# Attention on rows of x, the value weights behind it, and two sets of quarter-array products side by side

**Profile.** The page is one execution under the profiler, slowest core; times in us unless marked ns, Lnnn a source line. Parts: engine busy times, 40 slices in busy tenths (PEclk is TensorE's granted clock), DMA queues, the critical chain, the costliest instruction groups (busy, mean ns, idle before and its releaser), DMA issues.

```text
span 552.9 us, 25306 instructions; the slowest of 8 cores (543.4 to 552.9 us)
## 1 busy us (share of the span) xinstructions
PE 507.1 (92%) x10888; PEld 402.7 (73%) x10888; DVE 316.7 (57%) x711; ACT 322.2 (58%) x545; POOL 270.9 (49%) x428
## 2 busy tenths in 40 slices
PE   1899997999999999999999999999999999999422
PEld 1677776778877788777877788877887778877322
DVE  7334474555666655665566566665567666455541
ACT  1567765566666676666766667666666667664100
POOL 3315644554545555544544555554454555554510
PEclk9999998899999999999999999999999999999655
DMA  7920154355653555544555455544554432222333
GB/s 230 334 76 2 36 149 136 124 152 157 178 173 121 171 167 170 167 142 146 178 177 157 130 170 176 165 150 147 161 179 148 162 113 96 92 95 99 101 113 121
DMA packets 29438, 79.63 MB, mean 144 GB/s; under 512 B 5648, under 2 KB 5648, under 8 KB 29328
## 3 DMA queue, kind: packets, MB, share of 16 engines
q1 hardware_dynamic: 29184, 77.62, 44.7%
q10 hardware_dynamic: 144, 0.41, 0.3%
HBM read 33.96 MB, written 29.36 MB: 115 GB/s over the span
## 4 chain that ended last, share of the span: by engine, by line
PE 89%; issue 2%; SPq 2%; DVE 1%; POOL 1%; DMA 1%; DVEq 0%; POOLq 0%
PE ps_e L675 21%; PE ps_v L612 21%; PE ps_h L664 18%; PE ps_o L627 13%; PE ps_m L654 10%; SPq L247 2%; PE ps_m L646 2%; PE ps_m L639 2%; PE ps_m L647 1%; PE ps_m L640 1%; DVE res L535 1%; DMA att_bd<-att_t 1%; POOL att L312 1%; POOL cg L304 0%; DVE esum L495 0%
## 5 line engine op out<-in xcount | busy, mean ns | idle before, releaser
L372 ACT ACTIVATE hbd<-ps_h,h_bias,gscale 64x896 f32<-64x896 f32 x128 | 139.6, 1091 | 60.5 <-PE ps_h L664 58.8
L535 DVE SCALAR_TENSOR_TENSOR res<-ps_o,o_bias,xt 128x448 f32<-128x448 f32 x128 | 81.5, 678 | 149.8 <-PE ps_o L627 149.8
L675 PEld LDWEIGHTS ps_e<-xt,hbd 128*60 128x60 f32 x4096 | 117.8, 135 | 41.1 <-issue 41.1
L675 PE MATMUL ps_e<-xt,hbd 128*60 128x32 f32 x4096 | 124.9, 220 | 0.0
L612 PE MATMUL ps_v<-wts,xt 64*120 64x64 f32 x2048 | 121.7, 269 | 0.0
L612 PEld LDWEIGHTS ps_v<-wts,xt 64*120 64x120 f32 x2048 | 112.9, 182 | 3.9 <-issue 1.3
L304 POOL TENSOR_TENSOR cg<-cent,g_all 128x448 f32<-128x448 f32 x32 | 36.5, 1142 | 159.4 <-DVE cent L501 159.4
L664 PE MATMUL ps_h<-xt,wts 128*128 128x448 f32 x256 | 111.3, 558 | 0.0
L627 PE MATMUL ps_o<-att_bd,vs 56*64 56x56 f32 x4096 | 80.8, 231 | 27.7 <-DMA att_bd<-att_t 12.4
L627 PEld LDWEIGHTS ps_o<-att_bd,vs 56*64 56x64 f32 x4096 | 71.9, 144 | 33.5 <-DMA att_bd<-att_t 17.3
L381 ACT ACTIVATE vs<-ps_v 120x1024 f32<-120x1024 f32 x64 | 65.6, 1024 | 24.0 <-PE ps_v L612 24.0
(11 more groups left out here) (57 smaller groups left out, 441.4 us busy)
## 6 DMA issues: line engine op xcount, KB each, us to landing
xt<-in_x_t SPq DMA_DIRECT2D x64, 512.0 KB, 5.0
out_t<-res SPq DMA_DIRECT2D x64, 448.0 KB, 2.9
att_bd<-att_t SPq DMA_DIRECT2D x256, 56.0 KB
const<-in_consts ACTq DMA_DIRECT2D x1, 399.0 KB, 7.0
```

Source lines behind the costliest of these rows:

```text
L372: nc.scalar.activation(hbd[batch(b), q % 2, :, b, 0:ROWS].rearrange("p (y h) w -> p y h w", y=SIDES), ps_h[batch(b), :, 0:HALF].rearrange( ...
L535: nc.vector.scalar_tensor_tensor(out=res[:, q % RES_SLOTS].rearrange("p (i c w) -> p i c w", c=2, w=DATA)[:, :, c], in0=ps_o[:, c, 0:HALF] ...
L675: e = nc.tensor.matmul(ps_e[FOUR * c:FOUR * c + TALL, m * WIDE:(m + 1) * WIDE], hbd[:, q % 2, 2 * g + j].rearrange("p b w -> p (b w)")[:, ...
```

**Old kernel.**

| what | before |
|---|---|
| median time of 3 runs | 557.35 us |
| the profiled execution: its own time / span of its slowest core | 554.74 us / 552.9 us |
| matmuls (PE) busy | 507.1 us, 92% of the span |
| ScalarE (ACT) busy | 322.2 us, 58% |
| VectorE (DVE) busy | 316.7 us, 57% |
| GpSimd (POOL) busy | 270.9 us, 49% |
| DMA queue q1 | 77.62 MB, 44.7% of 16 engines |
| share of the chain of waits: energies, V, H, output, mixing | 21%, 21%, 18%, 13%, 10% |

**Task.**

```
g = group_norm(x, 32 groups of 2 embedding columns, statistics per batch entry)
q, k, v = g @ Wq.T + bq, g @ Wk.T + bk, g @ Wv.T + bv
energy  = q @ k.T                            # 14 x 14 for each batch entry and channel
energy1 = layer_norm(w_c @ energy) * ln_g + ln_b
att     = softmax(energy1 / 8)
out     = x + att @ v
```

**Modification.** V is no longer made. A second copy of x, with positions on the partitions and embedding columns along the free axis, is loaded for each pair (two transfers of 56 partitions x 4 KB), and the attention products read it in V's place; their result Z lies in ps_z with the two batch entries exchanged between the partition halves. ScalarE copies Z to SBUF one step later than the products, and then Wv, scaled by the norm, is applied to Z in four 64 x 64 products of 448 columns, which read and write opposite halves of the array. H, before two products with a 128 x 128 block-diagonal weight, is made by four 64 x 64 products on the diagonal, and the two sets are issued alternately. x is loaded without padding (56 columns a group, before 64, of which 56 were data). The output of a pair is made one step later. The group statistics are made twice, once for the exchanged halves.

```diff
+OWN, OTHER = 0, 1
+XS_SLOTS = 4
-O_LAG = 7
+Z_LAG = 7
+O_LAG = 8
...
-        aw = sb("aw", [P, P + EMB])
+        aw = sb("aw", [P, 2, EMB])
+        a_bd = sb("a_bd", [P, P])
-        wts = sb("wts", [P, W_SLOTS, P + EMB])
+        xs = sb("xs", [P, XS_SLOTS, SETS, BLOCKS, EMB])
+        a_wts = sb("a_wts", [P, W_SLOTS, EMB])
+        v_wts = sb("v_wts", [P, W_SLOTS, EMB])
+        zt = sb("zt", [P, 2, 2, HALF])
-        ps_v = psum("ps_v", [P, SETS, BLOCKS * EMB])
+        ps_z = psum("ps_z", [P, 2, 512])
...
# SyncE
+            def load_rows(q):
+                k = q % XS_SLOTS
+                after(sp, z_mm, q - XS_SLOTS + 1)
+                for c in range(2):
+                    sp.dma_start(xs[FOUR * c:FOUR * c + DATA, k].rearrange("p b i e -> p (b i e)"),
+                                 x_rows[q, c]).then_inc(xs_loaded[k], DMA)
...
-                after(sp, o_mm, UNIT * (u - BD_SLOTS + 1))
+                after(sp, z_mm, UNIT * (u - BD_SLOTS + 1))
...
+            for q in range(XS_SLOTS - 1):
+                load_rows(q)
             for q in STEPS:
                 o, u = q - O_LAG, (q - STATS_LEAD) // UNIT
+                if q - Z_LAG + XS_SLOTS - 1 >= XS_SLOTS - 1 and has(q - Z_LAG + XS_SLOTS - 1):
+                    load_rows(q - Z_LAG + XS_SLOTS - 1)
...
# ScalarE
-            def v_out(q):
-                act.wait_ge(v_mm, SETS * (q + 1))
-                after(act, o_mm, q - V_SLOTS + 1)
-                nc.scalar.activation(vs[0:V_ROWS, q % V_SLOTS].rearrange("p b i e -> p b (i e)"), ps_v[0:V_ROWS],
-                                     ACT.Copy).then_inc(vs_ready, 1)
+            def z_out(q):
+                act.wait_ge(z_mm, q + 1)
+                after(act, o_mm, SETS * (q - 1))
+                nc.scalar.activation(zt[:, q % 2], ps_z[:, :, 0:HALF], ACT.Copy).then_inc(zt_ready, 1)
...
-                nc.scalar.activation(wts[:, q % W_SLOTS], aw[:], ACT.Copy,
-                                     scale=gscale[:, k:k + 1]).then_inc(wts_ready, 1)
+                nc.scalar.activation(a_wts[:, q % W_SLOTS], aw[:, 0], ACT.Copy,
+                                     scale=gscale[:, OWN, k:k + 1]).then_inc(a_wts_ready, 1)
+            def scaled_v(q):
+                k = q % B_SLOTS
+                after(act, o_mm, SETS * (q - W_SLOTS + 1))
+                nc.scalar.activation(v_wts[:, q % W_SLOTS], aw[:, 1], ACT.Copy,
+                                     scale=gscale[:, OTHER, k:k + 1]).then_inc(v_wts_ready, 1)
...
# ScalarE's order in a step: energies_out(q-1), first_rsqrt, z_out(q-7), exponential, scaled_a(q+2),
# scaled_v(q-7), squares, h_out(q+1), mean_square(q+5)
...
# TensorE
-            def v_rows(q):
-                pe.wait_ge(wts_ready, q + 1)
-                pe.wait_ge(xt_loaded[q % X_SLOTS], fills(q))
-                after(pe, vs_ready, q)
-                for i in range(BLOCKS):
-                    for b in range(SETS):
-                        v = nc.tensor.matmul(ps_v[0:V_ROWS, b, i * EMB:(i + 1) * EMB],
-                                             columns(q, 2 * i * FOUR, V_ROWS)[batch(b)],
-                                             wts[batch(b), q % W_SLOTS, P:P + EMB], start=True, stop=True)
...
-            def outputs(q):
+            def attended(q):
                 u = q // UNIT
                 pe.wait_ge(att_moved[u % BD_SLOTS], moves(u))
-                pe.wait_ge(vs_ready, q + 1)
-                after(pe, res_ready, 2 * q)
+                pe.wait_ge(xs_loaded[q % XS_SLOTS], 2 * fills(q, XS_SLOTS))
+                after(pe, zt_ready, q)
                 for i in range(BLOCKS):
                     for c in range(2):
                         for b in range(SETS):
                             rows = slice(FOUR * c, FOUR * c + DATA)
-                            o = nc.tensor.matmul(ps_o[batch(b), c, i * DATA:(i + 1) * DATA],
-                                                 vs[rows, q % V_SLOTS, b, i],
+                            z = nc.tensor.matmul(ps_z[other(b), c, i * DATA:(i + 1) * DATA],
+                                                 xs[rows, q % XS_SLOTS, b, i],
                                                  att_bd[rows, u % BD_SLOTS, b, :, q % UNIT, i, 0:ROWS],
                                                  start=True, stop=True)
...
-                for j in range(SIDES):
-                    h = nc.tensor.matmul(ps_h[:, j, 0:HALF], wts[:, q % W_SLOTS, 0:P], data_columns(q, j),
-                                         start=True, stop=True)
-                h.then_inc(h_mm, 1)
+            def h_columns(q, b, j):
+                h = nc.tensor.matmul(ps_h[batch(b), j, 0:HALF], a_wts[batch(b), q % W_SLOTS],
+                                     columns(q, HALF * j, HALF)[batch(b)], start=True, stop=True)
+                if j == SIDES - 1:
+                    h.then_inc(h_mm, 1)
+            def outputs(q, b, c):
+                o = nc.tensor.matmul(ps_o[batch(b), c, 0:HALF], v_wts[other(b), q % W_SLOTS],
+                                     zt[other(b), q % 2, c], start=True, stop=True)
+                if c == 1:
+                    o.then_inc(o_mm, 1)
...
                             g, m = 2 * i + c, BLOCKS * j + i
-                            e = nc.tensor.matmul(ps_e[FOUR * c:FOUR * c + TALL, m * WIDE:(m + 1) * WIDE],
+                            e = nc.tensor.matmul(ps_e[FOUR * c:FOUR * c + TALL, m * ROWS:(m + 1) * ROWS],
                                                  hbd[:, q % 2, 2 * g + j].rearrange("p b w -> p (b w)")[:, 0:TALL],
-                                                 columns(q, g * FOUR + j * ROWS, WIDE), start=True, stop=True)
+                                                 columns(q, g * DATA + j * ROWS, ROWS), start=True, stop=True)
...
             for q in STEPS:
                 u = q // UNIT - 1
-                if has(q):
-                    v_rows(q)
-                if has(q - O_LAG):
-                    outputs(q - O_LAG)
+                if has(q - Z_LAG):
+                    attended(q - Z_LAG)
+                if has(q + 1):
+                    wait_for_h(q + 1)
+                if has(q - O_LAG):
+                    wait_for_outputs(q - O_LAG)
+                for j in range(SIDES):
+                    for b in range(SETS):
+                        if has(q + 1):
+                            h_columns(q + 1, b, j)
+                        if has(q - O_LAG):
+                            outputs(q - O_LAG, b, j)
                 if q % UNIT == 1 and has(q + 3):
                     group_means(q + 3)
                 if q % UNIT == 0 and has(q + 2):
                     bias_products(q + 2)
                 if q % UNIT == 0 and unit(u):
                     mixing(u)
-                if has(q + 1):
-                    h_columns(q + 1)
                 if has(q):
                     energies(q)
```

More of the change, by code:

```diff
@@ L37, with conv_preact_kernel @@
 LN_EPS = 1e-5
-def conv_preact_kernel(nc, x_t, consts, out_t, SEQ, EMB):
+def conv_preact_kernel(nc, x_t, x_rows, consts, out_t, SEQ, EMB):
     NP, _, COLS = x_t.shape
-    GROUPS = COLS // FOUR
     ROWS = PAIR * SEQ
     DATA = 2 * ROWS
+    GROUPS = COLS // DATA
     HALF = GROUPS // 2 * DATA
@@ L80, in conv_preact_kernel @@
         half_all = part["half"].rearrange("p (n s) -> p n s", s=PAIR)
-        minus_half = sb("minus_half", [P, GN_PAIRS])
+        minus_half = sb("minus_half", [P, 2, GN_PAIRS])
         three = sb("three", [P, NB])
@@ L86, in conv_preact_kernel @@
         res = sb("res", [P, RES_SLOTS, 2 * HALF])
-        wts = sb("wts", [P, W_SLOTS, P + EMB])
+        xs = sb("xs", [P, XS_SLOTS, SETS, BLOCKS, EMB])
+        a_wts = sb("a_wts", [P, W_SLOTS, EMB])
+        v_wts = sb("v_wts", [P, W_SLOTS, EMB])
+        zt = sb("zt", [P, 2, 2, HALF])
         hbd = sb("hbd", [P, 2, 2 * GROUPS, SETS, QUAD])
-        vs = sb("vs", [P, V_SLOTS, SETS, BLOCKS, EMB])
         stats = sb("stats", [P, 2, SIDES, 6])
         moments = sb("moments", [P, 2, GN_PAIRS, 2])
[L93 to L98, removed]
+        gnsq = sb("gnsq", [P, 2, GN_PAIRS])
+        gvar = sb("gvar", [P, 2, GN_PAIRS])
+        gve = sb("gve", [P, 2, GN_PAIRS])
+        gneg = sb("gneg", [P, 2, B_SLOTS])
+        gscale = sb("gscale", [P, 2, B_SLOTS])
         gshift = sb("gshift", [P, B_SLOTS])
@@ L132, in conv_preact_kernel @@
         at_small = NB * SEQ
-        group_moments = ps_m[:, at_small:at_small + 2 * GN_PAIRS].rearrange("p (n t) -> p n t", t=2)
-        at_bias = at_small + 2 * GN_PAIRS
+        at_bias = at_small + 4 * GN_PAIRS
+        group_moments = ps_m[:, at_small:at_bias].rearrange("p (o n t) -> p o n t", o=2, t=2)
         h_sums = ps_m[:, at_bias:at_bias + GN_PAIRS]
@@ L147, in conv_preact_kernel @@
         aggr_ready = sem("aggr_ready")
-        mean_sq_ready = sem("mean_sq_ready")
+        square_ready = sem("square_ready")
+        xs_loaded = [sem(f"xs_loaded{k}") for k in range(XS_SLOTS)]
         gm_mm = sem("gm_mm")
@@ L155, in conv_preact_kernel @@
```

(82 more changed lines are left out.)

34 lines of the change are left out of this document (13 added, 21 removed).

**Forecast.** TensorE was taken to bound the kernel: 11.74 us of work and 1.5 us of waits made 13.25 us a unit, 424 us in all; with 61 us start and drain 485 us, with longer drain 488 us, range 450 to 530.

**After the run.** Run time went up by 7.8%.

The changed kernel took 601.42 us (median of 4 runs, 596.15 to 604.38) against 562.23 us for the kernel before in the same comparison. The ratio is 1.078, with a 95% interval of 1.048 to 1.108: slower, where 488 us and "faster" were forecast. The medians take all four runs of each kernel, while the ratio takes only the two of each that had not fallen into a slower state. The profiled execution took 596.15 us, and the span of its slowest core is 594.3 us.

The account below looks back on a forecast made before the run.

Parts of the forecast that it names:

- V goes: 3.64 us a unit, all on the chain: On TensorE, dropping the V products frees 3.64 us a unit, all on the chain of waits, leaving 11.74 us of work.
- The eight quarter-array products cost what H costs today, 1.67 us: On TensorE, four H and four output products a pair overlap and together cost 1.67 us, as H alone did.
- the forecast's own way to the other side: Rival on TensorE: H and output quarters run two at a time, 3.3 us a pair, near 590 us; slower had 0.04.
- A wait of 1.3 us before H: TensorE waits 1.3 us before H, while ScalarE needs the centring, the squares and two H evictions after the mixing.
- The moves' wait and that wait overlap: 1.5 us for both: Eight attention moves hold the issuing queue 6.94 us a unit; their wait and the one before H overlap, together 1.5 us.
- The clock: TensorE's granted clock: the prediction gave it no term and no size.
- Two more row loads a pair go on that queue: Two more row loads a pair join the attention moves on the issuing queue; named without a time of their own.
- The forecast unit: One unit of two pairs on TensorE, forecast at 13.25 us against 15.38 us before.
- the time for start and drain: Time outside the thirty-two units: 61 us, taken over from the kernel before; a longer drain made 485 us into 488 us.

**Why the prediction was wrong.**

The main cause: the changed kernel is paced by a closed loop through the attention moves, and the waits in this loop bring half-clock stretches that lengthen it further: 16.25 us a unit on the mean, where 13.25 us were forecast and the kernel before took 15.40 us. The kernel before had this loop in a shorter form, about 12.7 us (an estimate from its trace: transpose 1.2, seven issues 6.0, the eighth from its issue to landing about 2.3 as at the end of its run, attention products 1.2, result to next transpose 2.0), so that TensorE's own work of 15.38 us a unit covered it. With the transpose put ahead of the output's result on VectorE, and the moves ahead of the store on SyncE, and nothing else changed, the kernel took 556.92 us in place of 601.42 us, level with the kernel before (ratio 0.996, 0.991 to 1.0015). With the row loads left out instead (a probe in which later pairs read the rows of earlier ones), it stayed at 596.26 us.

The steps of the forecast, one by one:

- *V goes: 3.64 us a unit, all on the chain.* Right as a reading of TensorE, whose work was forecast at 11.74 us a unit: where the waits were smallest (two more steps of lag and the row loads left out), it measured 12.16 us. V's time left TensorE, but it was also part of the cover under which the attention moves were issued and landed.
- *The eight quarter-array products cost what H costs today, 1.67 us.* Right. At full clock the 16 instructions of H and output, each recorded at 0.54 to 0.59 us, run from 302.19 to 303.93 us, 1.74 us, in the kernel with two more steps of lag and the row loads left out. So the forecast's own way to the other side, these products only two at a time and a time near 590 us, came near the measured time by luck; its mechanism did not occur. The Trainium skill, "TensorEngine Tiling (Array Packing)", Key Properties, says that different tiles can load weights and multiply in parallel; this trace agrees, with 1.74 us for the 16.
- *A wait of 1.3 us before H.* Right: 1.27 us once in most units, as soon as the larger wait was gone.
- *The moves' wait and that wait overlap: 1.5 us for both.* This is the step that failed. The overlap is right: the wait before H shows only in the five units from 100 to 480 us in which TensorE does not wait for the moves. But the wait for the moves was taken as a fixed remainder, and it belongs to a loop that sets the length of the unit; it came to 45.5 us from 100 to 480 us, up to 3.8 us at a time. The moves were priced as 6.94 us of a queue, and not followed on to what starts them. The transpose stands behind the result on VectorE, the result behind the output products, and these, with the H products between them, now stand behind the very attention products that the moves feed. That closes a loop: 1.2 us transpose, 5.6 to 6.5 us for the first seven issues, 2.1 to 4.3 us from the eighth issue to its landing, 1.2 to 2.0 us attention products, 1.7 to 3.4 us H and output, 2.0 us result, statistics and small steps until the next transpose: 15.27 us in one unit read piece by piece, 16.25 us on the mean, where 13.25 us were forecast.
- *The clock* was not in the sum, and this failed too. Before, TensorE had no pause over 0.5 us from 100 to 480 us and was granted 2.4 GHz; in the changed kernel it pauses up to 3.8 us for the moves and after most such pauses works at 1.2 GHz for some time (mean 0.82 to 0.93 from 100 to 480 us). Attention products behind such a pause took up to 1.98 us in place of 1.16 us. That work lies in the loop, so the pause lengthens it. Two units of the changed kernel kept the full clock throughout and lasted 14.54 and 14.76 us: longer than the forecast 13.25 us by the loop alone, but shorter than the old unit of 15.38 us. Of the 3.0 us by which the mean unit missed the forecast, about 1.4 us are then the loop at full clock, and about 1.6 us came with the lower clock and later landings (an estimate from these two units, in which the moves landed fast). So the lower clock behind the loop's waits is, as far as they show, what made the kernel slower and not only less fast than forecast; no run took the lower clock away and left the loop.
- *Two more row loads a pair go on that queue* was named, but no time was put on it. Once the loop was opened by two more steps of lag (564.76 us), leaving out 27.5 MB of row loads gave 516.95 us: 48 us that the forecast did not have. In that kernel TensorE's pauses inside a group of like products fell from 13 (23.3 us) to 2 (3.4 us) without the loads, and the clock from 200 to 400 us rose from 0.83-0.86 to 0.98; from 400 to 480 us it was 1.00 with the loads too. All 13 pauses end 1.0 to 1.6 us after the end of a 16 KB transfer of code, and all stand at the same place in TensorE's instructions, counted in rounds of 256: they are waits for the next block of code. How the row loads hold the code up is not shown: in 11 of the 13 cases the code transfer itself took the usual 1.0 to 1.3 us. The loads' issues left the queue with them, but in the kernel with the loads TensorE waited for no data transfer from 100 to 480 us. What the rest of the 48 us, beyond these pauses, is made of was not measured.

The forecast unit occurs: with more lag and without the row loads 18 of 31 units last 13.43 us. But their mean is 14.27 us (442.3 us in all), since others last up to 19.0 us, the longest ones early in the run. Outside them 516.8 - 442.3 = 74.5 us are left, as much as before (552.9 - 477.3 = 75.6 us), although three more steps of lag are in it. So the time for start and drain was not what failed.

**What to carry to other kernels.**

When work is taken off the engine that sets the pace, follow every chain that ends in one of its waits back through the in-order engines and queues until it closes on itself, and compare that loop's length with the new period; here 14.5 us at full clock and 16.25 us on the mean stood against 13.25 us. On an in-order engine, put the operation that starts a long transfer ahead of one that waits for the pacing engine. Price extra traffic not only by its issue time, but also by what else shares the DMA engines, code included, and price a pause of TensorE with the slower clock that can follow it.

**What the runs showed of the hardware.**

- Pauses of 1.27 us once a unit went with a granted clock of 0.98 from 200 to 480 us (two more steps of lag, row loads left out); pauses of mostly 1.3 to 2.0 us once a unit with 0.87 to 0.91 from 100 to 400 us (the same kernel with H evicted before the squares), yet with 1.00 from 405 to 490 us; pauses of up to 3.8 us with 0.82 to 0.93. The first two kernels took 516.95 and 532.05 us, although their pauses add up to the same, 31.2 and 32.1 us from 100 to 480 us.
- TensorE can pause at the end of a block of code: 13 pauses of 0.5 to 3.2 us in one run, each at the same place of a round of 256 of its instructions, each 1.0 to 1.6 us after the end of a 16 KB code transfer. In the longest the DMA engines were 89% busy with data. The kernel before had two such pauses, of 2.9 and 0.5 us. The Trainium skill, "Runtime: NRT & Kernel Launch", Instruction fetch mechanics, says that code comes in 16 KB blocks and that crossing a block is mostly hidden. The block size agrees with this trace, and so does "mostly", since 63 code transfers started in the time of those 13 pauses; but what was not hidden came to 23.3 us.
- One SBUF-to-SBUF move of 28 partitions kept the issuing queue for 0.75 us, a load or store of 448 KB over 128 partitions for some 0.4 us: the smaller transfer was the dearer one to issue.
